# Two waits inside the gather groups of GpSimd in a two-layer graph network kernel

## The chip, the cores and the metric

The kernel runs on one core of one Trainium2 chip. A core has five engines with an instruction stream each: TensorE (PE in the profile, its weight loads PEld), VectorE (DVE), ScalarE (ACT), GpSimd (POOL) and SyncE (SP, which here only starts DMA transfers). They meet through semaphores. The metric is the time of one execution on the device in microseconds (us), the median of several runs. Before the change it is 2254.55 us (three runs, 2252.67 to 2256.76).

## The reference

There are 6250 nodes with 128 numbers each and 106250 edges, sorted by their target node `dst`. Two layers follow each other; each first normalises the nodes and cuts negative numbers, then sends messages along the edges.

```python
h = max(layernorm(x), 0)                       # layer 0
msg = h[src] + edge_attr                       # one row of 128 per edge
m = segment_max(msg * beta, dst)
e = exp(msg * beta - m[dst])
agg = segment_sum(msg * e / segment_sum(e, dst)[dst], dst)
x = x + phm_linear(agg) + h

h = max(layernorm(x), 0)                       # layer 1, four heads of 32
Wx = h @ W.T
e = leaky_relu(a_src . Wx[src] + a_dst . Wx[dst])
alpha = softmax of e over the edges of each dst
x = x + elu(segment_sum(alpha * Wx[src], dst))
```

## The kernel before

The edges are cut into 208 groups of 512 (`NG`, `GE`), a group into four blocks of 128 edges (`GB` = 4), one edge on each of the 128 partitions. Both layers walk over the groups in order. Every engine has a loop of its own, written by hand through `sweep_edges`: a list of stages with a lag each, so that in one step an engine works on several groups (group g, g-1, ...). The first groups and the last ones are written out, the rest is a loop whose body holds eight groups (`RING` = 8). The order on an engine is the order of that list; nothing else schedules it.

**Gathers.** The row of each edge's source node is fetched by GpSimd with an indirect DMA, one of 128 rows for each block: four per group, `gather0` in layer 0 (line 655, from `h_dram` into the ring `ring_h` of four groups) and `gather1` in layer 1 (line 683, from `wx_dram` into the ring `msg` of eight groups). In these two loops GpSimd has nothing else to do. Ahead of a group's first gather its sequencer waits for the group's list of source indices (`listed`) and for the buffer: in layer 0 until ScalarE has lifted group g-4 out of the ring (`lifted`, at least g-3), in layer 1 until VectorE has multiplied the messages of group g-8 (`multiplied`, at least g-7). `apart` puts an idle instruction behind a wait. `later(g, n)` is true from group n on.

**Layer 0, one group.** SyncE loads the edge attributes into `msg` (line 499) and the running flags. ScalarE waits for the four gathers (`gathered`) and lifts the rows from `ring_h` to PSUM (`lift0`, line 811). VectorE adds the attributes (`add0`, line 1135). TensorE turns the message (`turn0`, four transposes at line 1389; the last one counts up `msgT`). VectorE then makes a segmented running maximum forward (line 1112) and backward (line 1117), TensorE turns back and subtracts (lines 1395 and 1399), ScalarE takes the exponentials (lines 793, 797), VectorE multiplies (line 1147), TensorE adds up the products and the weights by node with one-hot matrices (`segment_sums`, line 1380; the last matmul counts up `summed`), and ScalarE merges that window into `acc` (lines 769 to 777).

**Layer 1, one group.** VectorE makes the one-hot matrices (line 1096), TensorE turns them (line 1471) and fetches the targets' logits (line 1480), VectorE waits for the four gathers and forms the logits of 4 heads (line 1255), then follow the running maximum on 4 rows, the exponentials (lines 902, 905), the products (line 1278), the sums (line 1380, counting up `summed`) and the merge.

Ahead of layer 0 there is a setup of some 37 us to the first gather; VectorE's part of it ends later, at some 52 us. Between the layers, from the last gather of layer 0 to the first of layer 1, stand the division, the linear map and the normalisation.

The names that count here: `L0["msgT"]`, counted up by TensorE once for each turned group of layer 0, and `L1["summed"]`, counted up by TensorE once for each group whose sums are formed in layer 1.

Of the kernel before, what the change touches and what calls it, by code (L numbers as in the profile page):

```python
# [44 lines left out]
def apart(eng):  # L45


    eng.nop(nofuse=True)


def later(item, n):

    return not isinstance(item, int) or item >= n


def gnn_kernel(nc, x_in, src_in, dst_in, ea_in, rule_in, w0_in, bias_in, beta_in, w1_in, a_in, out):
# [34 lines left out]
    with ctx:  # L91
# [197 lines left out]
        def layer_sems(k):  # L289
            return dict(  # L290
                listed=sems(f"listed{k}_", 2),
                flagged=sems(f"flagged{k}_", 2),
                loaded=sems(f"loaded{k}_", (RING, 0)[k]),
                windowed=sems(f"windowed{k}_", (0, RING)[k]),
                gathered=sems(f"gathered{k}_", (HRING, RING)[k]),
                msgT=sem(f"msgT{k}"),
                lifted=sem(f"lifted{k}"),
                headed=sem(f"headed{k}"),
                added=sem(f"added{k}"),
                scanned=sem(f"scanned{k}"),  # L300
                dropped=sem(f"dropped{k}"),
                shifted=sem(f"shifted{k}"),
                unturned=sem(f"unturned{k}"),
                weighed=sem(f"weighed{k}"),
                onehots=sem(f"onehots{k}"),
                onehotsT=sem(f"onehotsT{k}"),
                spread=sem(f"spread{k}"),
                targets=sem(f"targets{k}"),
                logits=sem(f"logits{k}"),
                multiplied=sem(f"multiplied{k}"),  # L310
                summed=sem(f"summed{k}"),
                merged=sem(f"merged{k}"),
                factored=sem(f"factored{k}"),
                acts=sem(f"acts{k}"),
            )

        L0, L1 = layer_sems(0), layer_sems(1)
# [58 lines left out]
        def real_rows(g, b):  # L376
            if isinstance(g, int) and g == NG - 1:
                return max(0, min(P, E - (g * GE + b * P)))
            return P
# [207 lines left out]
        def _(pool):  # L587
# [52 lines left out]
            def gather0(g, s, use):  # L640
                if isinstance(g, int) and g < HALF:
                    pool.wait_ge(first_src, 16)
                    if g == 2:
                        pool.wait_ge(key_out, len(TABLE_BANKS))
                elif s < HALF:
                    pool.wait_ge(L0["listed"][0], 16 * use)
                else:
                    pool.wait_ge(L0["listed"][1], 16 * (use + 1))
                if later(g, HRING):
                    pool.wait_ge(L0["lifted"], g - (HRING - 1))  # L650
                apart(pool)
                for b in range(GB):
                    n = real_rows(g, b)
                    if n:
                        pool.indirect_dma_start(hg[0:n, s % HRING, b, :], None, h_dram,  # L655
                                                bass.IndirectOffsetOnAxis(ap=meta_g[0:n, s, b:b + 1], axis=0)
                                                ).then_inc(L0["gathered"][s % HRING], 16)

            sweep_edges(pool, [(0, gather0)])

            pool.wait_ge(pool_sum, len(POOL_SUMS))
# [13 lines left out]
            def gather1(g, s, use):  # L675
                pool.wait_ge(L1["listed"][s // HALF], 16 * (use + 1))
                if later(g, RING):
                    pool.wait_ge(L1["multiplied"], g - (RING - 1))
                apart(pool)
                for b in range(GB):  # L680
                    n = real_rows(g, b)
                    if n:
                        pool.indirect_dma_start(msg[0:n, s, b, :], None, wx_dram,  # L683
                                                bass.IndirectOffsetOnAxis(ap=meta_g[0:n, s, b:b + 1], axis=0)
                                                ).then_inc(L1["gathered"][s], 16)

            for u in range(WXB):
                pool.wait_ge(wx_stored[u], 16 * ((NBAT - 1 - u) // WXB + 1))
            sweep_edges(pool, [(0, gather1)])


# [863 lines left out]
```

## Time and profile before

| | before |
|---|---|
| median of the runs | 2254.55 us |
| the profiled execution: its own time | 2252.84 us |
| its span, first to last instruction | 2251.1 us |
| TensorE busy | 1935.1 us (86%) |
| VectorE busy | 1986.8 us (88%) |
| ScalarE busy | 1418.0 us (63%) |
| GpSimd busy | 1640.8 us (73%) |
| mean granted clock of TensorE | 0.952 of full speed |

Durations are read from that one profiled execution; 1.7 us of its time lie outside the span. A row of the timeline or of a group names line, engine, operation, `written<-read` and a count; idle time of the engine in front of it follows in brackets, with what ended it ("issue": nothing that the profile shows). Of a DMA that GpSimd starts, the busy time is GpSimd's own work on it, not the transfer. "POOLq" and the like are an engine's sequencer, which reads ahead of the engine; its waits are instructions of their own (line 48).

### The profile page before, as it was taken

What the parts mean: (1) busy time and instruction counts of PE and PEld (TensorE: products, weight loads), DVE (VectorE), ACT (ScalarE), POOL (GpSimd) and SP (SyncE); (2) the same over time, 40 slices, a digit from 0 to 9 for tenths busy, and PEclk for the clock granted to TensorE, in tenths of its full rate; (3) what the DMA queues carried; (4) which work ended last, traced back from release to release, by engine and by line L of the source; (5) the groups of instructions that cost most, each with busy time, mean ns of one, the idle gap of its engine ahead of it and who ended that gap; (6) DMA issues with size and microseconds to landing.
All of it is one profiled execution on the core that took longest, in us unless ns stands there. A gap on an engine that the chain in (4) does not pass through costs nothing.

```text
span 2251.1 us, 61657 instructions
## 1 busy us (share of the span) xinstructions
PE 1935.1 (86%) x14541; PEld 1708.1 (76%) x14542; DVE 1986.8 (88%) x3873; ACT 1418.0 (63%) x3494; POOL 1640.8 (73%) x1739
## 2 busy tenths in 40 slices
PE   2888888888888888888969999999999999999996
PEld 1777767777777777677768888888888888888886
DVE  7999999999999999899759988988888888888886
ACT  3677777777777777777635555555555555555556
POOL 5777777777777777777527777777777777777774
PEclk9999999999999999999868999999999999999998
DMA  6444444444444444444023333333333333333331
GB/s 215 124 130 135 134 133 134 127 133 132 133 137 127 129 136 133 133 133 116 8 82 62 60 59 59 59 59 59 59 59 58 58 59 59 58 59 59 58 60 67
DMA packets 318697, 213.52 MB, mean 95 GB/s; under 512 B 169938, under 2 KB 279074, under 8 KB 318642
## 3 DMA queue, kind: packets, MB, share of 16 engines
q0 software_dynamic: 53184, 112.31, 20.4%
q1 hardware_dynamic: 264608, 100.15, 17.1%
q8 instruction: 23, 0.38, 0.1%
q10 hardware_dynamic: 850, 0.43, 0.1%
q14 instruction: 32, 0.26, 0.0%
HBM read 200.69 MB, written 10.29 MB: 94 GB/s over the span
## 4 chain that ended last, share of the span: by engine, by line
POOL 46%; issue 22%; DMA 13%; DVE 8%; PE 5%; ACT 4%; SPq 1%; ACTq 1%; POOLq 1%; DVEq 0%
POOL msg L683 25%; POOL ring_h L655 20%; DMA ring_h<-h_dram,meta_g 9%; DMA msg<-wx_dram,meta_g 2%; DVE seg_max L1117 2%; DVE sums L1112 2%; ACT banks L811 2%; PE sums L1380 1%; PE sums L1437 1%; DVE onehot L1096 1%; ACT acc L777 1%; DVE prod L1278 1%; SPq L556 1%; ACT sums L797 0%; POOL wgt L703 0%
## 5 line engine op out<-in xcount | busy, mean ns | idle before, releaser
L683 POOL DMA_INDIRECT msg<-wx_dram,meta_g x831 | 789.9, 951 | 300.4 <-issue 246.3
L655 POOL DMA_INDIRECT ring_h<-h_dram,meta_g x831 | 784.8, 944 | 265.3 <-issue 244.7
L1380 PE MATMUL sums<-onehot,prod 128*128 128x128 f32 x3296 | 686.0, 292 | 18.7 <-issue 6.8
L1380 PE MATMUL sums<-onehot,wgt 128*128 128x128 f32 x3296 | 668.4, 286 | 0.0
L1380 PEld LDWEIGHTS sums<-onehot,prod 128*128 128x128 f32 x3296 | 530.3, 202 | 52.6 <-issue 51.5
L1380 PEld LDWEIGHTS sums<-onehot,wgt 128*128 128x128 f32 x3296 | 532.2, 203 | 0.0
L777 ACT ACTIVATE acc<-sums 128x1022 f32 x410 | 419.5, 1023 | 0.1
L811 ACT ACTIVATE banks<-ring_h,sign 128x512 f32<-128x512 f32 x208 | 143.9, 692 | 266.6 <-DMA ring_h<-h_dram,meta_g 265.5
L1399 PEld LDWEIGHTS sums<-neg_ident,seg_max 128*128 128x128 f32 x1664 | 219.4, 192 | 100.0 <-issue 99.5
L1389 PE MATMUL banks<-ident,msg 128*128 128x128 f32 x832 | 136.7, 287 | 159.4 <-DVE msg L1135 159.3
L1112 DVE TENSOR_TENSOR_SCAN sums<-flags,seg_max,banks 4x512 f32<-4x512 bf16 x207 | 264.1, 1276 | 5.1 <-PE banks L1489 3.2
L1112 DVE TENSOR_TENSOR_SCAN banks<-flags,seg_max,banks 128x512 f32<-128x512 bf16 x207 | 264.4, 1277 | 0.0
L1117 DVE TENSOR_TENSOR_SCAN seg_max<-flags,banks 128x512 f32<-128x512 bf16 x208 | 253.9, 1220 | 7.2
L1117 DVE TENSOR_TENSOR_SCAN seg_max<-flags,sums 4x512 f32<-4x512 bf16 x208 | 251.1, 1207 | 7.2
L1389 PEld LDWEIGHTS banks<-ident,msg 128*128 128x128 f32 x832 | 88.3, 142 | 197.7 <-issue 182.5
L769 ACT ACTIVATE carried<-acc,scale 128x2 f32 x414 | 121.3, 293 | 174.1 <-PE sums L1380 152.1
L1399 PE MATMUL sums<-neg_ident,seg_max 128*128 128x128 f32 x1664 | 220.0, 275 | 0.0
L1480 PEld LDWEIGHTS banks<-window,onehotT 128*128 128x128 f32 x1664 | 211.0, 199 | 10.1 <-issue 8.8
L1135 DVE SCALAR_TENSOR_TENSOR msg<-msg,sign,banks 128x512 f32<-128x512 f32 x208 | 155.1, 746 | 70.3 <-ACT banks L811 61.9
L1395 PE MATMUL sums<-msg,ident 128*128 128x512 f32 x416 | 214.2, 597 | 2.3 <-ACT sums L797 2.2
L1480 PE MATMUL banks<-window,onehotT 128*128 128x4 f32 x1664 | 205.2, 247 | 9.1 <-DMA window<-wx_dram 8.8
L902 ACT ACTIVATE sums<-logit_d 128x16 f32<-128x16 f32 x208 | 39.0, 188 | 255.9 <-DVE logit_d L1270 255.0
(215 smaller groups left out, 2882.6 us busy)
## 6 DMA issues: line engine op xcount, KB each, us to landing
msg<-in_edge_attr SPq DMA_DIRECT2D x207, 256.0 KB
flags<-flag_dram SPq DMA_DIRECT2D x52, 512.2 KB
window<-wx_dram SPq DMA_DIRECT2D x832, 2.0 KB
ring_h<-h_dram,meta_g POOLq DMA_INDIRECT x831
msg<-wx_dram,meta_g POOLq DMA_INDIRECT x831
wx_dram<-msg SPq DMA_DIRECT2D x13, 272.0 KB, 2.1
nodes<-in_x SPq DMA_DIRECT2D x6, 512.0 KB, 7.0
h_dram<-acc SPq DMA_DIRECT2D x12, 256.0 KB
```

Of the source, the lines that this page charges most:

```text
L655: pool.indirect_dma_start(hg[0:n, s % HRING, b, :], None, h_dram, bass.IndirectOffsetOnAxis(ap=meta_g[0:n, s, b:b + 1], axis=0)).then_inc( ...
L683: pool.indirect_dma_start(msg[0:n, s, b, :], None, wx_dram, bass.IndirectOffsetOnAxis(ap=meta_g[0:n, s, b:b + 1], axis=0)).then_inc(L1["ga ...
L777: act.activation(acc[:, :, bass.ds(node + 1, WIN - 1)], where[:, :, 1:WIN], ACT.Copy).then_inc(k["merged"], 1)
L811: act.activation(row_psum, ring_h[:, s % HRING, :], ACT.Copy, scale=sign[:, 0:1]).then_inc(L0["lifted"], 1)
L1112: dve.tensor_tensor_scan(run, flag[:, 0:GE], data, before, ALU.add, ALU.max).then_inc(k["scanned"], 1)
L1117: dve.tensor_tensor_scan(seg_max[0:n, par, ::-1], flag[:, GE:0:-1], run[:, ::-1], -BIG, ALU.add, ALU.max).then_inc(k["scanned"], 1)
L1135: dve.scalar_tensor_tensor(msg[:, s, :, 0:D], msg[:, s, :, 0:D], sign[:, 0:1], row_psum.rearrange("p (b d) -> p b d", b=GB), ALU.mult, ALU.add
L1380: ins = pe.matmul(where[:, j, bass.ds(off, P)], what[:, slot, b, :], onehot[:, s, b, :], start=(b == 0), stop=(b == GB - 1), skip_group_ch ...
L1389: ins = pe.transpose(bank[s % 2][:, b * P:(b + 1) * P], msg[:, s, b, 0:D], ident[:, :])
L1395: pe.matmul(shift_psum.rearrange("p (b d) -> p b d", b=GB), ident[:, :], msg[:, s, :, 0:D], start=True, stop=False, skip_group_check=True)
L1399: ins = pe.matmul(shift_psum[:, b * P:(b + 1) * P], seg_max[:, s % 2, b * P:(b + 1) * P], neg_ident[:, :], start=False, stop=(b == GB - 1) ...
L1480: ins = pe.matmul(bank[1][:, b * H:(b + 1) * H], onehotT[:, s % 2, b * P:(b + 1) * P], window[:, s, b, :], start=True, stop=True)
```

## The change

Inside each group of gathers GpSimd gets one more wait. In layer 0, from group 2 on, ahead of the second gather (b = 1): until the messages of group g-2 are turned. In layer 1, from group 6 on, ahead of the fourth gather (b = 3): until the sums of group g-6 are formed. Each is followed by an idle instruction (`apart`). No buffer, transfer or computation changes, and the other engines' instructions are the same in the same order.

```diff
@@ gather0 @@
                 apart(pool)
                 for b in range(GB):
+                    if b == 1 and later(g, 2):
+                        pool.wait_ge(L0["msgT"], g - 1)
+                        apart(pool)
                     n = real_rows(g, b)
                     if n:
                         pool.indirect_dma_start(hg[0:n, s % HRING, b, :], None, h_dram,
@@ gather1 @@
                 apart(pool)
                 for b in range(GB):
+                    if b == 3 and later(g, 6):
+                        pool.wait_ge(L1["summed"], g - 5)
+                        apart(pool)
                     n = real_rows(g, b)
                     if n:
                         pool.indirect_dma_start(msg[0:n, s, b, :], None, wx_dram,
```

GpSimd at the start of layer 0, gathers of groups 2, 3 and 4, before (a row is an instruction, with its count and the semaphores that it waits for; `first_src` and `key_out` stand for the lists of the first groups):

```order
L655 DMA ring_h<-h_dram,meta_g 128x128 [waits first_src,key_out]
L655 DMA ring_h<-h_dram,meta_g 128x128 x3
L655 DMA ring_h<-h_dram,meta_g 128x128 [waits first_src]
L655 DMA ring_h<-h_dram,meta_g 128x128 x3
L655 DMA ring_h<-h_dram,meta_g 128x128 [waits listed0_1,lifted0]
```

The same place on GpSimd in the changed kernel, where the line of the gather is 658:

```order
L658 DMA ring_h<-h_dram,meta_g 128x128 [waits first_src,key_out]
L658 DMA ring_h<-h_dram,meta_g 128x128 [waits msgT0]
L658 DMA ring_h<-h_dram,meta_g 128x128 x2
L658 DMA ring_h<-h_dram,meta_g 128x128 [waits first_src]
L658 DMA ring_h<-h_dram,meta_g 128x128 [waits msgT0]
```

Of three gathers that followed the first without a wait, the first of them now waits for the turned messages; groups 0 and 1 stay as they were.

GpSimd in layer 1, gathers of groups 6 and 7 and the head of the loop, before:

```order
L683 DMA msg<-wx_dram,meta_g 128x136 [waits listed1_1]
L683 DMA msg<-wx_dram,meta_g 128x136 x3
L29 UNCONDITIONAL_BRANCH
L29 ISA
L678 ISA [waits listed1_0]
L683 DMA msg<-wx_dram,meta_g 128x136 [waits multiplied1]
L683 DMA msg<-wx_dram,meta_g 128x136 x3
```

The same place on GpSimd in the changed kernel, where the line of the gather is 689:

```order
L689 DMA msg<-wx_dram,meta_g 128x136 [waits listed1_1]
L689 DMA msg<-wx_dram,meta_g 128x136 x2
L689 DMA msg<-wx_dram,meta_g 128x136 [waits summed1]
L29 UNCONDITIONAL_BRANCH
L29 ISA
L681 ISA [waits listed1_0]
L689 DMA msg<-wx_dram,meta_g 128x136 [waits multiplied1]
L689 DMA msg<-wx_dram,meta_g 128x136 x2
L685 REGISTER_ALU
L689 DMA msg<-wx_dram,meta_g 128x136 [waits summed1]
```

The last gather of a group now has a wait of its own; in the loop a register operation that makes the awaited count stands in front of it.

## Rows read from the trace of the kernel before

**Rows 1.** The page's chain that ended last: share of the span by engine.

```profile
POOL 46%; issue 22%; DMA 13%; DVE 8%; PE 5%; ACT 4%; SPq 1%; ACTq 1%; POOLq 1%; DVEq 0%
```

**Rows 2.** The page's costliest groups: count | busy us, mean ns | idle before, releaser.

```profile
L683 POOL DMA_INDIRECT msg<-wx_dram,meta_g x831 | 789.9, 951 | 300.4 <-issue 246.3
L655 POOL DMA_INDIRECT ring_h<-h_dram,meta_g x831 | 784.8, 944 | 265.3 <-issue 244.7
```

**Rows 3.** Who waited for whom: us in total, times, longest us.

```profile
ACT banks L811 <- DMA ring_h<-h_dram,meta_g: 265.5, 195, 7.7
...
DVE logit_v L1255 <- DMA msg<-wx_dram,meta_g: 69.2, 157, 3.5
```

**Rows 4.** Stretches: length, busy us (count) of PE, PEld, DVE, ACT, POOL; clock, DMA.

```profile
52.70:63.00 10.30, 6.39 (x22) 4.59 (x23) 9.89 (x14) 2.08 (x3) 7.76 (x9) 0.50 0.24 67
...
100.00:1000.00 900.00, 758.46 (x5415) 638.63 (x5413) 821.38 (x1083) 643.62 (x1443) 680.32 (x721) 1.00 0.46 132
1200.00:2200.00 1000.00, 924.48 (x7582) 859.04 (x7581) 897.26 (x2193) 578.03 (x1599) 757.03 (x797) 0.94 0.31 59
```

**Rows 5.** GpSimd's timeline, start of layer 0: start us, us, instruction, [idle before].

```profile
47.55 1.20 POOL L655 DMA_INDIRECT ring_h<-h_dram,meta_g  x1 [0.31 <-issue]
49.05 0.94 POOL L655 DMA_INDIRECT ring_h<-h_dram,meta_g  x1 [0.30 <-DMA meta_g<-meta]
...
52.80 0.94 POOL L655 DMA_INDIRECT ring_h<-h_dram,meta_g  x1 [0.30 <-issue]
...
55.30 0.94 POOL L655 DMA_INDIRECT ring_h<-h_dram,meta_g  x1 [0.30 <-issue]
```

**Rows 6.** Sequencer waits, 51 to 54.2 us: ns min/median/max, first and last start.

```profile
L48 POOLq EVENT_SEMAPHORE  x1: 2911/2911/2911, 51.3 to 51.3; - x1
```

**Rows 7.** The same view, 1158 to 1160 us, ahead of layer 1.

```profile
L48 POOLq EVENT_SEMAPHORE  x1: 42/42/42, 1159.4 to 1159.4; - x1
```

**Rows 8.** GpSimd's timeline, first gather of layer 1.

```profile
1160.21 1.04 POOL L683 DMA_INDIRECT msg<-wx_dram,meta_g  x1 [47.40 <-DMA wx_dram<-msg]
```

**Rows 9.** Stretches, lines 655 (POOL) and 1389 (PE, PEld) alone: busy us (count).

```profile
34.00:603.36 569.36, 428.11 (x453) 0.99 0.47 135
...
34.00:601.38 567.38, 74.34 (x448) 47.91 (x448) 0.99 0.47 135
```

**Rows 10.** GpSimd's timeline, middle of layer 0.

```profile
518.47 0.94 POOL L655 DMA_INDIRECT ring_h<-h_dram,meta_g  x1 [0.30 <-issue]
...
603.37 0.94 POOL L655 DMA_INDIRECT ring_h<-h_dram,meta_g  x1 [0.30 <-issue]
```

**Rows 11.** TensorE's timeline, turning matmuls of layer 0.

```profile
53.47 1.09 PE L1389 MATMUL banks<-ident,msg 128*128 128x128 f32 x4 [2.63 <-DVE msg L1135]
...
516.52 0.65 PE L1389 MATMUL banks<-ident,msg 128*128 128x128 f32 x4 [1.12 <-DVE msg L1135]
...
600.75 0.65 PE L1389 MATMUL banks<-ident,msg 128*128 128x128 f32 x4 [0.94 <-DVE msg L1135]
```

**Rows 12.** Stretches, lines 683 (POOL) and 1380 (PE, PEld) alone, layer 1.

```profile
1160.00:1194.00 34.00, 25.56 (x27) 0.52 0.32 58
...
1160.00:1193.04 33.04, 3.49 (x16) 3.51 (x16) 0.50 0.31 57
```

**Rows 13.** GpSimd's timeline, layer 1.

```profile
1194.01 0.95 POOL L683 DMA_INDIRECT msg<-wx_dram,meta_g  x1 [0.31 <-issue]
...
1711.39 1.06 POOL L683 DMA_INDIRECT msg<-wx_dram,meta_g  x1 [0.30 <-issue]
...
1725.24 0.94 POOL L683 DMA_INDIRECT msg<-wx_dram,meta_g  x1 [0.30 <-issue]
```

**Rows 14.** TensorE's timeline, last sum matmuls of two groups of layer 1.

```profile
1192.54 0.51 PE L1380 MATMUL sums<-onehot,wgt 128*128 128x128 f32 x2
...
1721.04 0.64 PE L1380 MATMUL sums<-onehot,wgt 128*128 128x128 f32 x2
```

**Rows 15.** VectorE's timeline, the four one-hot operations of a group of layer 1.

```profile
1710.97 0.86 DVE L1096 TENSOR_SCALAR onehot<-iota_f,meta_g 128x128 f32<-128x128 f32 x4
```

## The prediction

> **What bounds the kernel now.** First I read the chain of work that ended last, then the costliest groups, then who waits for the gathers, and last single stretches of GpSimd's and TensorE's timelines. The chain puts 46% on GpSimd itself and 22% on its "issue" gaps [rows 1]. Both gather lines show one gather of 128 rows as 944 to 951 ns of work and about 0.3 us of issue gap, with next to no other idle time [rows 2]. On the other side the readers stand waiting: ScalarE's lift waited 195 times for a layer 0 gather to land, VectorE's first logit operation 157 times for a layer 1 gather [rows 3]. In 900 us in the middle of layer 0 GpSimd starts 721 gathers, one each 1.248 us; in 1000 us of layer 1 it starts 797, one each 1.255 us; the other engines have room, VectorE the least (821 of 900 us busy) [rows 4]. So a group of four gathers takes 5.0 us in both layers, the gather stream has no gaps, and it sets the length of both layers. A stop of GpSimd is therefore lost time: nothing later makes it up, since the stream already runs at its own pace.
>
> **What the change adds.** In each group of layer 0 GpSimd's sequencer stops between gather 0 and gather 1 until TensorE has turned the messages of group g-2. In layer 1 it stops ahead of gather 3 until TensorE has added the sums of group g-6. Nothing is removed. Behind the wait stand the rest of the group's gathers and then those of all later groups; nothing else is queued on GpSimd in these loops. SyncE's list loads and the lifts follow the landings, so they move along with the gathers.
>
> **Price of the instruction itself.** There is already one wait with an idle instruction ahead of each group's gather 0. Gather 0 of group 3 at 52.80 us comes after the same 0.30 us as gather 2 at 55.30 us [rows 5], and from 51.3 us on the sequencer even stood in such a wait for 2.9 us [rows 6], while the engine went on from gather to gather (49.05 to 55.30 us are five steps of 1.25 us). The sequencer is ahead of the engine, so a wait that ends early enough costs nothing: I take zero for the 408 added waits (206 and 202). The bound on the other side would be the gap itself, 0.3 us each; no row shows a wait paid that way.
>
> **When does a wait end too late?** I need the time from the end of a wait to the first gather behind it. Ahead of layer 1 the last wait starts at 1159.4 us and takes 0.04 us [rows 7]; the gather starts at 1160.21 us [rows 8], so 0.8 us. With the engine kept busy it cannot be more than that. A wait is free if it ends 0.8 us or more ahead of the time at which its gather would have started anyway.
>
> Layer 0, middle: up to 603.36 us there are 453 gathers, so the one at 603.37 us is gather 1 of group 113 (4 x 113 + 1 = 453 before it). Up to 601.38 us 448 turning matmuls have run, that is all of groups 0 to 111, and the last four ended at 600.75 + 0.65 = 601.40 us [rows 9 to 11]. The wait of group 113 would end 1.97 us ahead of need. Over groups 20 to 206, 187 pairs taken in this way, the smallest margin is the one of group 96: turned at 516.52 + 0.65 = 517.17 us, gather at 518.47 us, 1.30 us [rows 10, 11]. Also more than 0.8, so I price the steady part of layer 0 at zero. It is no wide margin: 0.5 us at the narrowest.
>
> Layer 0, start: here the gathers are far ahead of their readers. Group 2's gather 1 (the tenth gather) starts at 49.05 us [rows 5], while VectorE is still busy with setup, and TensorE turns group 0 only at 53.47 us, in 1.09 us [rows 11]. The added wait holds gather 1 of group 2 until 54.56 us, and the engine, which has only gather 0 of that group left (done at 47.55 + 1.20 = 48.75 us), stands still. With the 0.8 us of reaction it starts at 55.4 us: **6.4 us later than now**. Does a second stop follow? From the last gather of a group to its turned messages it is 601.40 - (603.37 - 6 x 1.249) = 5.5 us. Gather 3 of group 2 would start at 57.9 us, its messages be turned at about 63.4 us, or 63.8 at the slower turning rate of that stretch; gather 1 of group 4 is due at 55.4 + 10.0 = 65.4 us. That leaves 1.6 us, more than 0.8. So there is one stop, and all later groups of layer 0 come 6.4 us late. Today the readers start late too but catch up with the gathers; that catching up is what is given away.
>
> Layer 1, start: up to 1194.00 us there are 27 gathers, so the one at 1194.01 us is gather 3 of group 6. Sixteen sum matmuls, those of group 0, are done by 1192.54 + 0.51 = 1193.05 us [rows 12 to 14]. Margin 0.96 us, just over 0.8: zero, with 0.3 us as upper bound. Later it grows: at 1725.24 us gather 3 of group 112 starts, and the sums of group 106 ended at 1721.04 + 0.64 = 1721.68 us, 3.6 us before [rows 13, 14]. Zero.
>
> **Sum.** +6.4 us at the start of layer 0, 0 elsewhere. Against the profiled execution's 2252.84 us (span 2251.1) that is 2259.2 us. The median of the runs, 2254.55, lies 1.7 us above that execution; I set the forecast on the median: 2254.55 + 6.4 = **2261.0 us**, or 0.28% more.
>
> **A rule against the trace.** In layer 1 gathers meet VectorE's four one-hot operations: the one at 1711.39 us, which starts inside the 0.86 us of these operations, takes 1.06 us instead of 0.94 [rows 13, 15], and the mean of layer 1 is 951 ns against 944 in layer 0 [rows 2]; times 831 that is 5.8 us in all. The Trainium skill, page "SBUF — State Buffer", section "Who interferes with whom", says that a VectorE tensor_scalar can take the port pair that it shares with GpSimd for its whole length, and that GpSimd then stands fully blocked. By that rule some 0.86 us would be lost in each of 207 groups, an estimate of 178 us, and a wait that steers gathers away from these operations could win much of it; the trace does not agree, it has 5.8 us to win.
>
> **Rivals.**
> (a) *TensorE's slow stretch grows.* From 52.7 to 63.0 us the granted clock is 0.50, the lower of its two levels [rows 4]; four turning matmuls take 1.09 us there and 0.65 us at 600.75 us [rows 11], a factor of 1.7. In those 10.3 us TensorE will have less to do than now, because group 2 comes late, so the clock may rise later. One more such stretch at the lower level: TensorE's 758 of 900 us, or 0.84 of 5.0 us per group [rows 4], become 7.1 us, so it falls 10.3 x (1 - 5.0/7.1) = 3.0 us behind; with 0.8 us of spare margin (1.6 - 0.8) GpSimd stops for a further 2.2 us: 2263.2 us. A like delay at the start of layer 1, where the margin is only 0.96 us, would bring 2.8 more, 2266 at the far end. For it: the first groups run at the lower level now. Against it: TensorE's queue fills again at once.
> (b) *The stop is absorbed, or the wait is no wait for the engine*, because layer 0's end hangs on something else: 2254.5 us. Against it: the waits for the gathers and their unbroken step [rows 3, 4].
> (c) *The gathers of layer 1 fall elsewhere*, clear of the one-hot operations: minus 5.8 us, 2255.2 us, within 0.2%. For it: the slowed gather at 1711.39 us [rows 13]. Against it: with 3.6 us of margin the waits of layer 1 never touch the stream, and the readers follow the same landings as now.
> (d) *Faster*: mechanism (c) without the stop at the start. It decides for faster if the start costs under 1.3 us (5.8 less the 4.5 us that are 0.2%): 2254.55 - 5.8 = 2248.8 us. Only that line of layer 1 has anything to give; the 1.248 us step of layer 0 has not varied.
>
> **How the numbers follow.** Forecast 0.60, (a) 0.18, (b) 0.09, (c) 0.09, (d) 0.04. The range 2255.0 to 2267.0 us takes in the forecast, (a) to its far end with some 1 us for the spread of the runs, and (c); it leaves out (b), (d) and a tail of (a), under 2 in 10. A measurement of this kernel can tell about 0.2%, 4.5 us, from no change. Slower by more: the forecast but for 0.08 at its lower edge, and (a), 0.70. Within: that 0.08, (b) and (c), 0.26. Faster: 0.04.
>
> **What would show it.** In the changed kernel's timeline one idle gap of some 6.7 us on GpSimd at 48.8 us, released by TensorE's turning line, then an unbroken step of 1.25 us to the end of layer 0, whose last gather comes 6.4 us later than now. In layer 1 no gap over 0.3 us. Long waits of GpSimd's sequencer in nearly every group, without idle time of the engine. The forecast is wrong if gaps of more than 0.3 us recur in later groups (then the reaction time is longer than 0.8 us, or the margin shrinks once the gathers no longer run ahead), or if layer 0 ends where it ends now.

## The result and the profile after

| | before | after |
|---|---|---|
| median of the runs, us | 2254.32 | 2268.41 |
| range of the runs, us | 2252.67 to 2257.68 | 2265.31 to 2271.48 |
| ratio to before, 95% interval | | 1.006 (1.0049 to 1.0071) |
| profiled execution: its time, span, us | 2252.84, 2251.1 | 2267.56, 2265.8 |
| first gather of layer 1, start in us | 1160.21 [rows 8] | 1173.90 |

The change costs 14.1 us (eight executions of each kernel; the 2254.55 us ahead of the prediction are the median of the first three). The forecast was slower by 6.4 us, in a range that ended at 2267.0; the sign was right, the time lies above the range. The 14.7 us between the two spans are the size to explain.

The page of the changed kernel: the chain that ended last, shares of the span by engine (against [rows 1]), then the costliest groups of the two gather lines (658 and 689 now; count | busy us, mean ns | idle before, releaser; against [rows 2]).

```profile
POOL 27%; issue 25%; PE 19%; DVE 16%; DMA 8%; ACT 2%; SPq 1%; POOLq 1%; DVEq 0%; ACTq 0%
...
L689 POOL DMA_INDIRECT msg<-wx_dram,meta_g x831 | 791.3, 952 | 298.8 <-issue 217.3
L658 POOL DMA_INDIRECT ring_h<-h_dram,meta_g x831 | 785.5, 945 | 280.5 <-issue 251.8
```

The work of a gather has not changed (945 against 944 ns, 952 against 951). What grew is the idle time ahead of layer 0's gathers, 265.3 to 280.5 us: 15.2 us. Layer 1's did not grow (300.4 to 298.8).

Who waited for whom, against [rows 3], in us in total, times, longest us:

```profile
ACT banks L817 <- DMA ring_h<-h_dram,meta_g: 284.0, 203, 6.3
...
POOL ring_h L658 <- issue: 251.8, 799, 2.0
...
POOL ring_h L658 <- PE banks L1395: 13.8, 25, 6.5
```

The last line is the wait that was to be expected, once 6.5 us long. The middle one is not: the longest "issue" gap is 2.0 us, where the pace of the gathers shows 0.30.

GpSimd's timeline of the changed kernel, the start of layer 0 (against [rows 5]), the stretch around 185 us, the end of layer 0 and the start of layer 1; start us, length us, instruction, [idle before <- releaser]:

```profile
47.64 1.20 POOL L658 DMA_INDIRECT ring_h<-h_dram,meta_g  x1 [0.30 <-issue]
55.37 0.94 POOL L658 DMA_INDIRECT ring_h<-h_dram,meta_g  x1 [6.53 <-PE banks L1395]
...
65.35 0.94 POOL L658 DMA_INDIRECT ring_h<-h_dram,meta_g  x1 [0.30 <-issue]
...
184.05 0.94 POOL L658 DMA_INDIRECT ring_h<-h_dram,meta_g  x1 [0.30 <-issue]
186.75 0.95 POOL L658 DMA_INDIRECT ring_h<-h_dram,meta_g  x1 [1.75 <-issue]
...
1089.35 0.89 POOL L658 DMA_INDIRECT ring_h<-h_dram,meta_g  x1 [0.30 <-issue]
...
1173.90 1.04 POOL L689 DMA_INDIRECT msg<-wx_dram,meta_g  x1 [45.92 <-DMA wx_dram<-msg]
```

TensorE's timeline of the changed kernel, the turning matmuls (line 1395) that end the wait of group 2 and the wait of group 28, against [rows 11]:

```profile
53.53 1.09 PE L1395 MATMUL banks<-ident,msg 128*128 128x128 f32 x4 [2.61 <-DVE msg L1141]
...
182.80 0.65 PE L1395 MATMUL banks<-ident,msg 128*128 128x128 f32 x4 [1.07 <-DVE msg L1141]
```

**The stop at the start.** Gather 1 of group 2 starts at 55.37 us instead of 49.05 [rows 5], 6.3 us later; the turn of group 0 ended at 53.53 + 1.09 = 54.62 us, so the reaction is 0.75 us. No second stop: gather 1 of group 4, at 65.35 us, has the usual 0.30 us ahead of it.

**Seven more gaps.** In the whole of layer 0 there are eight gaps over 0.4 us ahead of a gather. The other seven stand at gather 1 of groups 28, 54, 80, 106, 132, 158 and 184, exactly 26 groups apart; they are 1.75, 0.93, 1.60, 1.61, 1.99, 1.07 and 1.53 us long. In the first of them the turn ended at 182.80 + 0.65 = 183.45 us. The gather was due one step after the one before it, at 184.05 + 1.25 = 185.30 us. The wait thus ended 1.85 us ahead of need, a margin as I had read it in the kernel before, and the gather came 3.30 us after the turn all the same, 1.45 us late. In all seven the reaction, from the end of the turn to the start of the gather, is 3.28 to 3.30 us, where it was 0.75 us at the start.

The sequencer's own records show where the 2.5 us go: the starts of the waits of GpSimd's sequencer (number, ns min/median/max, first and last start), once in an ordinary group and once in group 28.

```profile
L48 POOLq EVENT_SEMAPHORE  x2: 17/30/43, 178.2 to 179.7; - x2
...
L48 POOLq EVENT_SEMAPHORE  x2: 17/30/43, 183.5 to 187.5; - x2
```

Both times the first record is the wait for the turn and the second the wait ahead of the next group, with three gathers to hand to the engine in between. That takes the sequencer 1.5 us as a rule and 4.0 us in group 28: a pause of 2.5 us behind the wait, while it issues gathers, and not in the wait.

**The books.** Each gap less the usual 0.30 us: 6.2 us at the start and 8.4 us in the seven, 14.6 us together, against 14.7 us between the spans. The last gather of layer 0 comes at 1089.35 us, 15.3 us later than before (1074.06), the first of layer 1 13.7 us later; the rest takes 1.0 us longer, which I did not follow. That the two sums meet within 0.1 us is in part luck: the stretch between the layers alone, from the last gather of one to the first of the other, takes 86.2 us before, 84.6 after and 84.6 to 88.3 us in the traces of experiments 1 to 4.

Stretches of the changed kernel: length, busy us (count) of PE, PEld, DVE, ACT, POOL, then TensorE's granted clock, DMA share and GB/s, against [rows 4]:

```profile
52.70:63.00 10.30, 3.23 (x13) 2.46 (x14) 6.88 (x10) 1.38 (x2) 5.80 (x7) 0.50 0.13 35
100.00:1000.00 900.00, 754.22 (x5358) 635.30 (x5356) 813.33 (x1072) 638.04 (x1427) 674.09 (x715) 1.00 0.46 131
1200.00:2200.00 1000.00, 924.44 (x7566) 859.02 (x7567) 895.62 (x2196) 575.33 (x1588) 757.45 (x797) 0.93 0.31 59
...
63.00:65.00 2.00, 2.00 (x5) 0.97 (x5) 1.94 (x2) 0.00 (x0) 1.70 (x2) 0.50 0.27 66
```

In 900 us of layer 0 GpSimd now makes 715 gathers instead of 721. Layer 1 makes 797, as before. The last row is the start of rival (a): TensorE, which had less to do from 52.7 to 63.0 us (3.23 instead of 6.39 us busy), still runs at the lower level until 65.0 us.

### The profile page after: what moved, and what is told of

Its sections match the earlier page's. It is cut to its first block, busy times and chain, and to the rows that moved or that the text cites. A ratio compares the mean times of both kernels' runs of the same rounds, so it can differ in the third digit from the quotient of the medians.

```text
span 2265.8 us, 62161 instructions
## 1 busy us (share of the span) xinstructions
PE 1939.1 (86%) x14541; PEld 1711.2 (76%) x14542; DVE 1986.7 (88%) x3873; ACT 1418.3 (63%) x3494; POOL 1643.0 (73%) x1739
## 4 chain that ended last, share of the span: by engine, by line
POOL 27%; issue 25%; PE 19%; DVE 16%; DMA 8%; ACT 2%; SPq 1%; POOLq 1%; DVEq 0%; ACTq 0%
POOL ring_h L658 20%; PE sums L1386 8%; POOL msg L689 6%; DVE sums L1118 5%; DVE seg_max L1123 5%; DMA msg<-wx_dram,meta_g 4%; DMA ring_h<-h_dram,meta_g 3%; PE banks L1495 2%; PE banks L1477 1%; DVE onehot L1102 1%; PE banks L1486 1%; PE banks L1504 1%; PE sums L1443 1%; DVE prod L1284 1%; PE banks L1506 1%
## 5 line engine op out<-in xcount | busy, mean ns | idle before, releaser
L689 POOL DMA_INDIRECT msg<-wx_dram,meta_g x831 | 791.3, 952 | 298.8 <-issue 217.3
L658 POOL DMA_INDIRECT ring_h<-h_dram,meta_g x831 | 785.5, 945 | 280.5 <-issue 251.8
```

Source lines behind the costliest of these rows:

```text
L689: pool.indirect_dma_start(msg[0:n, s, b, :], None, wx_dram, bass.IndirectOffsetOnAxis(ap=meta_g[0:n, s, b:b + 1], axis=0)).then_inc(L1["ga ...
```

## The experiments

The theory after the result ("pause"): the sequencer of GpSimd pauses for 2.5 us once in about 104 gathers. In the kernel before, by the sequencer's records in the trace, it is some ten gathers (12.9 us) ahead of the engine in layer 0, and that lead shrinks to between 10.3 and 11.3 us at groups 29, 55, 81, ..., 185, the seven lowest from group 20 on: this fits a pause that is there too and costs nothing. The wait of layer 0 ties the sequencer to the turn, with 1.6 to 2.7 us in hand at the seven places, and each pause shows by what it exceeds that margin. Six runs (1 to 4, 8 and 12) tested which part of the change costs what and whether the margin decides; six (5 to 7 and 9 to 11) asked what sets the pause off. The edits are against the changed kernel unless said otherwise.

**1. The wait of layer 0 alone.** Without

```
-                    if b == 3 and later(g, 6):
-                        pool.wait_ge(L1["summed"], g - 5)
-                        apart(pool)
```

> The changed kernel with the wait of layer 0 alone. Theory (pause): the changed kernel's 14 us are 6.3 us of the stop at group 2 and 8.4 us in seven stops of 0.6 to 1.7 us, at groups 28, 54, ... 184, where the gather starts 3.28 us after the wait's release instead of 0.75; all of it is in layer 0, so 2268 us, as in the changed kernel. Rival (both waits cost): part of the 14 us belongs to layer 1, and this kernel lies clearly below 2268, around 2260.

Measured: 2267.36 us, 1.0059 (1.0043 to 1.0076). The same eight gaps; the one of group 28 again:

```profile
184.45 0.94 POOL L658 DMA_INDIRECT ring_h<-h_dram,meta_g  x1 [0.30 <-issue]
187.10 0.95 POOL L658 DMA_INDIRECT ring_h<-h_dram,meta_g  x1 [1.71 <-issue]
```

The whole loss comes from layer 0's wait.

**2. The wait of layer 1 alone.** The three lines of layer 0's wait are taken out instead.

> The changed kernel with the wait of layer 1 alone. Theory (pause): its margin is 3 us and more in nearly all groups and over 3.3 us where a pause falls, so nothing: 2254 us, no gap over 0.4 us on GpSimd. Rival (both waits cost): 2257 to 2262 us.

Measured: 2254.31 us, 1.0001 (0.9992 to 1.0011). Who waited, in that run (layer 0's gathers are line 655, layer 1's 686):

```profile
POOL ring_h L655 <- issue: 248.7, 816, 0.3
...
POOL msg L686 <- issue: 216.4, 710, 0.3
...
POOL msg L686 <- PE sums L1383: 28.6, 94, 0.3
```

No gap over 0.4 us ahead of any gather of either layer apart from its first. Layer 1's wait costs nothing. It says little of the margin, though: in the changed kernel the sequencer is at the wait of the next group at most 1.08 us after this one in all of layer 1, so no pause falls behind it.

**3. Layer 0's wait only from group 8 on.**

```
-                    if b == 1 and later(g, 2):
+                    if b == 1 and later(g, 8):
```

> The wait of layer 0 begins at group 8 instead of 2. Theory (pause): the stop at the start goes, the seven later stops stay at the same groups: 8.4 us, 2262.7 us. Rival (lost lead): the later stops only exist because the start took away the gathers' lead and the readers' reserve; then they go as well, 2254 to 2256 us.

Measured: 2261.3 us, 1.0034 (1.0021 to 1.0046). The stop at the start is gone, but for 0.55 us at group 8; the seven gaps remain (1.61, 1.09, 1.48, 1.38, 1.74, 0.96 and 1.42 us):

```profile
178.26 0.94 POOL L658 DMA_INDIRECT ring_h<-h_dram,meta_g  x1 [0.30 <-issue]
180.82 0.95 POOL L658 DMA_INDIRECT ring_h<-h_dram,meta_g  x1 [1.61 <-issue]
```

So the seven gaps do not follow from the lead that the readers lose at the start. The two parts of the loss stand apart: 7.7 us here by the ratio, and the other 6.4 of the 14.1 us at the start.

**4. The wait for one group further back.**

```
-                    if b == 1 and later(g, 2):
-                        pool.wait_ge(L0["msgT"], g - 1)
+                    if b == 1 and later(g, 3):
+                        pool.wait_ge(L0["msgT"], g - 2)
```

> The wait of layer 0 asks for the messages of group g-3 instead of g-2, from group 3 on, so it ends one group (5.0 us) earlier: margin 7.1 instead of 2.1 us. Theory (pause of 2.5 us in the sequencer): 7.1 is more than 3.3, no stop at groups 28, 54, ...; at the start gather 1 of group 3 is held until 54.6 + 0.75 = 55.4 instead of 54.05 us: 1.3 us, 2255.6 us. Rival (each added wait costs, 14 us over 206 waits): 2262 to 2268 us.

Measured: 2255.19 us, 1.0006 (0.9997 to 1.0016). One gap, at gather 1 of group 3:

```profile
55.49 0.94 POOL L658 DMA_INDIRECT ring_h<-h_dram,meta_g  x1 [1.57 <-PE banks L1395]
```

With 5.0 us more in hand no pause shows. It is still there: GpSimd's sequencer, from the wait of group 28 to the wait ahead of group 29, as above:

```profile
L48 POOLq EVENT_SEMAPHORE  x2: 17/30/43, 173.5 to 177.4; - x2
```

That is 4.0 us again, and by the sequencer's records so it is at groups 54, 80, 106, 132, 158 and 184 and at no other. The margin hides it. As many waits are executed but for one, so the instruction itself is free.

**5. No margin at all.** The wait is for the turn of the group just before:

```
-                    if b == 1 and later(g, 2):
-                        pool.wait_ge(L0["msgT"], g - 1)
+                    if b == 1 and later(g, 1):
+                        pool.wait_ge(L0["msgT"], g)
```

> The wait of layer 0 asks for the messages of group g-1, from group 1 on, so that no gather is ever started ahead and each reaction is seen without cover. The readers' chain of 5.0 to 5.5 us plus three steps and 0.75 us then sets a period of 8.2 to 8.8 us per group instead of 5.0: about 2920 to 3050 us. Theory (pause, by count of gathers): the reaction is 0.75 us in all groups but 28, 54, 80, 106, 132, 158 and 184, where it is 3.28 us: the same groups as in the changed kernel, though they now come at other times. Rival (by time, every 130 us): a long reaction every 15 groups or so.

Measured: 3030.95 us (one execution). Now every group shows its reaction. GpSimd's and TensorE's timelines around group 28:

```profile
282.17 0.94 POOL L658 DMA_INDIRECT ring_h<-h_dram,meta_g  x1 [3.52 <-PE banks L1395]
...
285.91 0.94 POOL L658 DMA_INDIRECT ring_h<-h_dram,meta_g  x1 [0.30 <-issue]
292.81 0.95 POOL L658 DMA_INDIRECT ring_h<-h_dram,meta_g  x1 [5.96 <-issue]
```

```profile
280.77 0.65 PE L1395 MATMUL banks<-ident,msg 128*128 128x128 f32 x4 [2.35 <-DVE msg L1141]
...
288.87 0.65 PE L1395 MATMUL banks<-ident,msg 128*128 128x128 f32 x4 [3.88 <-DVE msg L1141]
```

282.17 - (280.77 + 0.65) = 0.75 us in group 27, 292.81 - (288.87 + 0.65) = 3.29 us in group 28. Of the 207 reactions exactly seven are long, 3.28 to 3.29 us, at the same groups 28, 54, 80, ... as in the changed kernel; the others are 0.75 us. A group takes 8.74 us here, so the pauses are 227 us apart instead of 131: they come with the progress of the loop, not with time.

**6. The same with 64 rows in each gather from group 4 on**, against experiment 5:

```
-                    n = real_rows(g, b)
+                    n = min(real_rows(g, b), P // 2 if later(g, HRING) else P)
```

> As the kernel before this one, but from group 4 on each gather of layer 0 fetches only 64 of its 128 rows (the other 64 rows keep what an earlier group left there: that part of the computation is left out). If the pause comes by the count of gathers, it stays at groups 28, 54, ...; if by the count of rows, 14464 rows ahead of the first pause and 13312 between two mean gather 210 (gather 2 of group 52), then every 208 gathers (groups 104, 156). By time: neither.

Measured: 2988.41 us (one execution). Neither expected case came. No reaction to the wait is long any more; the pauses stand ahead of gather 0 of groups 32, 61, 90, ..., 206, 29 groups or 116 gathers apart. The one of group 61:

```profile
558.75 0.91 POOL L658 DMA_INDIRECT ring_h<-h_dram,meta_g  x1 [0.31 <-issue]
560.60 0.90 POOL L658 DMA_INDIRECT ring_h<-h_dram,meta_g  x1 [0.94 <-issue]
```

**7. One more gather ahead of the loop**, against the changed kernel, into a buffer that is free at that time (ScalarE, which uses it later, waits for the new semaphore ahead of its own loop):

```
+            pool.wait_ge(first_src, 16)
+            pool.indirect_dma_start(wgt[:, WGT - 1, 0, :], None, h_dram,
+                                    bass.IndirectOffsetOnAxis(ap=meta_g[:, 0, 0:1], axis=0)
+                                    ).then_inc(extra, 16)
```

> The changed kernel with one more gather of 128 rows ahead of layer 0's loop, into a buffer that is free there. By count, the pause moves from gather 1 to gather 0 of the same groups. Gather 0 is due 5.9 us after the release of the wait before it and would be ready some 4.5 us after it, so it hides: only the 6.3 us at the start stay, and the extra gather itself lies in that stop: 2260.6 us. Rival (the pause belongs to the group or to the wait): 2268 us as in the changed kernel.

Measured: 2266.48 us, 1.0059 (1.0042 to 1.0075). A miss: the pauses did not move to a place where they are covered. The gaps stand at the same gather 1 of the same groups, 0.94 to 1.70 us long:

```profile
184.49 0.95 POOL L659 DMA_INDIRECT ring_h<-h_dram,meta_g  x1 [0.30 <-issue]
186.94 0.94 POOL L659 DMA_INDIRECT ring_h<-h_dram,meta_g  x1 [1.50 <-issue]
```

A plain count of gathers from the first one on is not what sets the pause off.

**8. The wait ahead of gather 3 instead of gather 1.**

```
-                    if b == 1 and later(g, 2):
+                    if b == 3 and later(g, 2):
```

> The wait of layer 0 stands ahead of gather 3 instead of gather 1, for the same messages (group g-2). Theory (pause): at the start gather 3 of group 2 is held until 55.4 instead of 51.55 us, 3.8 us; the pause falls on gather 1, two gathers behind the wait of the group before, due 7.1 us after its release and ready 4.3 us after it: hidden. Sum 2258.1 us. Rival (every wait costs, wherever it stands): 2265 us and more.

Measured: 2257.81 us, 1.0017 (1.0007 to 1.0026). One gap, at the start:

```profile
50.59 0.94 POOL L658 DMA_INDIRECT ring_h<-h_dram,meta_g  x1 [0.30 <-issue]
55.37 0.94 POOL L658 DMA_INDIRECT ring_h<-h_dram,meta_g  x1 [3.83 <-PE banks L1395]
```

The turn and the start of the held gather are where they were (55.37 us); two more gathers run ahead of it, which is 2.5 us won at the start. The pauses cost nothing, and the greater margin is not what hides them: from this wait to the one of the next group the sequencer now takes 0.9 us at most in every group, so no pause falls behind the wait any more.

**9. A fifth gather in each group**, against experiment 5, into a buffer that nothing reads:

```
+                if later(g, 1):
+                    pool.wait_ge(extra, 16 * g)
+                    apart(pool)
+                pool.indirect_dma_start(spare_rows[:, :], None, h_dram,
+                                        bass.IndirectOffsetOnAxis(ap=meta[:, 0, 0:1], axis=0)
+                                        ).then_inc(extra, 16)
```

> The run without cover (each group's gather 1 waits for the turn one group back, 3030.95 us) with a fifth gather in each group of layer 0, into a buffer that nothing reads. In the run without cover the 3.28 us reactions stood at gather 1 of groups 28, 54, 80, ..., 26 groups or 104 gathers apart. If the pause of GpSimd's sequencer comes by the number of gathers, it comes every 104 to 105 gathers, now 21 groups: about 9 or 10 long reactions. If it comes by the number of groups (waits, passes of the loop), it stays at 26 groups: 7 long reactions at 28, 54, 80, .... Time: the fifth gather lies beside the landing of the others, about 3030 to 3045 us, and at most 208 x 1.25 = 260 us more if it does not.

Measured: 3039.71 us (one execution). From group 42 on the pauses stand ahead of gather 2 of groups 42, 62, 82, ..., 202, 20 groups or 100 gathers apart, with gaps of 1.95 to 1.96 us; one shows earlier, 1.14 us ahead of gather 3 of group 22. The one of group 42:

```profile
414.05 0.94 POOL L660 DMA_INDIRECT ring_h<-h_dram,meta_g  x1 [4.21 <-PE banks L1404]
416.94 0.94 POOL L660 DMA_INDIRECT ring_h<-h_dram,meta_g  x1 [1.95 <-issue]
```

That is near the 21 groups of a count by gathers and far from the 26 of a count by groups. More gathers per group bring the pause earlier. The first one comes after 113 gathers of layer 0 here as in experiment 5, and gather 2, ahead of which the pauses stand, has no wait of its own: the pause does not belong to the wait.

**10. 16 rows in each gather from group 4 on**, against experiment 5:

```
-                    n = real_rows(g, b)
+                    n = min(real_rows(g, b), 16 if later(g, HRING) else P)
```

> The run without cover, with only 16 rows in each gather of layer 0 from group 4 on (part of the computation is left out: 112 of 128 messages of each block are not fetched). At 128 rows the pauses stood 104 gathers apart, at 64 rows 116. If a gather uses up something in a fixed part and a part by its rows, the line through these two gives 1/116 - 48/64 x (1/104 - 1/116) = 0.00788 of it per gather, 127 gathers or 31 to 32 groups between pauses. If the difference between 104 and 116 has nothing to do with rows, the pauses stay at 26 or 29 groups. If it goes by rows alone it would be 8 times 104. Time about 2980 us.

Measured: 2932.06 us (one execution). The pauses stand where they stood with 64 rows, at groups 32, 61, 90, ..., 206: 116 gathers apart again, not 127. It is not the rows that fill something up: from 128 to 64 rows the distance changed, from 64 to 16 it did not. The costliest groups of experiments 6 and 10:

```profile
L658 POOL DMA_INDIRECT ring_h<-h_dram,meta_g x831 | 748.1, 900 | 1039.9 <-PE banks L1395 831.8 <-issue 195.0 <-DMA h_dram<-acc 13.1
```

```profile
L658 POOL DMA_INDIRECT ring_h<-h_dram,meta_g x831 | 697.6, 839 | 1033.6 <-PE banks L1395 824.8 <-issue 196.3 <-DMA h_dram<-acc 12.6
```

**11. Four more gathers ahead of the loop**, against experiment 5, the first of them:

```
+            pool.wait_ge(first_src, 16)
+            pool.indirect_dma_start(spare_rows[:, :], None, h_dram,
+                                    bass.IndirectOffsetOnAxis(ap=meta_g[:, 0, 0:1], axis=0)
+                                    ).then_inc(extra, 16)
+            pool.wait_ge(extra, 16)
...
```

> The run without cover with four more gathers (128 rows each, each waiting for the one before) ahead of the loop of layer 0. If the pause comes by the gathers made since the start, it comes one group earlier: long reactions at groups 27, 53, 79, 105, 131, 157, 183. If by groups or passes of the loop, at 28, 54, 80, 106, 132, 158, 184 as in the run without cover. Time 3031 us plus at most 4 x 3 us ahead of the loop.

Measured: 3054.92 us (one execution), 12 us more than the bound, with a group every 8.83 us instead of 8.74, which I did not follow. The long reactions stand at groups 28, 54, 80, ..., 184, unmoved, though four more gathers went before (group 27 shows a lesser one, 0.96 us, which I did not follow):

```profile
296.35 0.94 POOL L660 DMA_INDIRECT ring_h<-h_dram,meta_g  x1 [0.30 <-issue]
303.76 0.94 POOL L660 DMA_INDIRECT ring_h<-h_dram,meta_g  x1 [6.47 <-issue]
```

This agrees with experiment 7: what is gathered ahead of the loop does not count.

**12. The wait ahead of gather 2.**

```
-                    if b == 1 and later(g, 2):
+                    if b == 2 and later(g, 2):
```

> The changed kernel without its wait in layer 1, no: the changed kernel whole, but the wait of layer 0 stands ahead of gather 2 of each group instead of gather 1, so that one more gather (a step of 1.25 us) lies ahead of it as cover. If a reaction of 3.28 us meets a margin that grows by 1.25 us: the stop at the start 6.23 - 1.25 = 4.98 us, and of the seven excesses at the pauses (1.45, 0.63, 1.30, 1.31, 1.69, 0.77, 1.23 us) only what is over 1.25 us is left, 0.20 + 0.05 + 0.06 + 0.44 = 0.75 us; in all 2254.3 + 5.7 = 2260.0 us, gaps over 0.4 us at the start and at most at four pauses. If a pause costs its time wherever the wait stands: 2254.3 + 5.0 + 8.4 = 2267.7 us. If it needs gather 1's place: 2259.3 us with no gap at a pause.

Measured: 2262.84 us against 2257.74 of the kernel before, run beside it, 1.0021 (1.0012 to 1.003), 5.1 us more; 5.7 or 5.0 were expected. One gap:

```profile
49.50 0.94 POOL L658 DMA_INDIRECT ring_h<-h_dram,meta_g  x1 [0.30 <-issue]
55.73 0.95 POOL L658 DMA_INDIRECT ring_h<-h_dram,meta_g  x1 [5.29 <-PE banks L1395]
```

None of the seven shows, not even at group 132, where a gap of 0.74 us (0.30 + 0.44) was to come if only the margin had grown; that a pause costs its time wherever the wait stands (2267.7 us expected) falls as well. What is left is the third case, that it needs gather 1's place. The sequencer's records, from the wait of group 28 to the wait ahead of group 29, agree:

```profile
L48 POOLq EVENT_SEMAPHORE  x2: 17/30/43, 182.7 to 183.7; - x2
```

That is 1.0 us, and in no group more than 1.4: the pause no longer falls behind the wait. It falls ahead of it, it seems, where the sequencer would wait anyway: at groups 80 and 184 it comes to the wait 0.36 us after the turn has ended, at all others from group 4 on within 0.04 us.

**Together.** The same wait costs 14.1 us ahead of gather 1, 5.1 ahead of gather 2, 3.8 ahead of gather 3 (by the ratio; the medians differ by 4.6), and about 1 us for a group further back (1.0006, an interval that holds no change). From gather 2 on what is left is the stop at the start alone. That a pause behind the wait costs what it exceeds the margin is shown group by group: in the changed kernel and in experiments 1 and 3 the reaction is 3.28 to 3.30 us at each of the seven places, whatever the gap; in experiment 4 the same pause behind the same wait has a greater margin and costs nothing. Experiments 8 and 12 show another way out, a wait behind which no pause falls. What sets the pause off is open. It does not go by time (5), by rows in proportion (10), by passes of the loop (9) or by gathers since the start (7, 11); it comes once in 100 to 116 gathers of the loop. It is no load of code that the trace shows either: the two queues that carry instructions (q8 and q14 on the page) moved no packet between 172.3 and 1057.7 us of the changed kernel, where all seven pauses lie. No version that beats the kernel before came out of these runs: each wait only takes from the gather stream.

## Why the prediction was wrong

- **What bounds the kernel: right.** Every stop of the gather stream was lost time, 14.6 us of gaps for 14.7 us of span, and nothing later made it up beyond the scatter between the layers.
- **Price of the instruction, zero: right.** Experiments 2 and 4 run hundreds of the added waits within 0.1% of the kernel before.
- **The stop at the start, 6.4 us: right in place, cause and size.** Predicted gather 1 of group 2 at 55.4 us, measured 55.37; no second stop at group 4.
- **The steady part of layer 0, zero: wrong; this step failed.** Its sentence was "With the engine kept busy it cannot be more than that", said of a reaction of 0.8 us taken from one single wait [rows 7, 8]. It was more in seven groups of 205, 3.28 to 3.30 us. The margins were right (1.30 us at the narrowest and 1.97 at group 113 in the kernel before; 1.6 to 2.7 us at the seven places in the one after), but 1.3 to 2.7 us cover 0.75 and not 3.3. That term is 8.4 us where I had 0; a pause of 2.5 us in the sequencer, which the single reaction did not contain, stands in its place. What sets it off stays open. The same text gave the sign to look for, gaps over 0.3 us that recur in later groups, "then the reaction time is longer than 0.8 us", and that is what the trace shows.
- **Layer 1, zero: right** (experiment 2, 1.0001), also at its start, where I had a margin of 0.96 us. That was in part luck: the same reasoning from one reaction stood behind it, and it held because no pause fell behind that wait.
- **Rival (a), the slow stretch grows:** its time, 2263 to 2266 us, is the nearest of all, but not by its mechanism. The slow stretch did last longer (clock 0.50 from 63.0 to 65.0 us, where the kernel before has 1.00), and brought no second stop. Experiment 3, in which the stop at the start is all but gone, still has the seven gaps.
- **Rivals (b), (c) and (d)** fell: the stop was not absorbed, and the mean gather of layer 1 went from 951 to 952 ns. By the rule of the Trainium skill, page "SBUF — State Buffer", section "Who interferes with whom", that I had weighed there, gathers that meet VectorE's one-hot operations could lose far more (the estimate was 178 us in all); this trace too does not agree, with its mean of 952 ns.
- **The range** ended 1.4 us too low. It took in the uncertainty of the clock, not that of the one reaction time on which the zero rested. The rows bounded it from above only by the sequencer's lead: the kernel before never stopped, so anything up to that could hide there (the shorter lead at groups 29, 55, 81, ... was in its trace), and the steady part should have had an upper end above zero.

## What to carry to other kernels

A queue that is always ahead hides whatever its sequencer does; a wait that ties it to a fresh result takes that cover away, and the stalls that nobody saw before are paid in full above the margin. Before pricing a margin at zero, take the reaction time from many waits and look at its longest, not at one: here 97 in 100 were covered and the other 3 in 100 together cost more (8.4 us) than the stop that was foreseen (6.2 us). Where such a wait is wanted, wait for an older group: with 5.0 us more margin about 1 of the 14.1 us was left. A place further back in the same group left 5.1 and 3.8 us; that helped at the start by the gathers that run ahead of the wait, and later because the pauses of this loop no longer fell behind it, on which another loop cannot count.

## What the runs showed of the hardware

- In layer 0 of this kernel GpSimd's sequencer pauses for 2.5 us while it issues indirect gathers, once in 104 gathers of 128 rows (100 with five in a group, 116 with 64 or 16 rows). Where the pause falls behind a wait it lengthens the reaction to the semaphore from 0.75 to 3.28 us.
- An indirect gather of 64 or 16 rows is hardly cheaper than one of 128: a mean of 900 and 839 ns against 943 to 945, with the same 0.30 us between two of them. Half the rows save 5% of a gather's time, an eighth of them 11%.
- TensorE's clock stayed at 0.50 for some 2 us longer when the engine got less to do at the start of layer 0 (3.23 instead of 6.39 us busy in 10.3 us); no second stop came of it.
